# A two-layer graph network on one core: 41 sender chunks by rows in place of 30, byte addresses, and basis moves of two pairs

### What is the reference?

```python
# layer 0
h = features @ W_lin.T
basis = gaussian_smearing(edge_distances)                 # 50 values an edge
ef = shifted_softplus(basis @ Wf1 + bf1) @ Wf2 + bf2
messages = h[senders] * ef
agg = jax.ops.segment_sum(messages, receivers, num_segments=N_NODES)
x = _layernorm(x + shifted_softplus(agg @ Wm1 + bm1) @ Wm2 + bm2)
# layer 1
emb = _radial_embedding(edge_length)                      # 8 values an edge
w = (silu(silu(emb @ mlp_w0 + mlp_b0) @ mlp_w1 + mlp_b1) @ mlp_w2 + mlp_b2).reshape(-1, 4, MUL)
ss, vv = xs[senders], xv[senders]                         # rows of the "up" table
m0, m1 = w[:, 0] * ss, w[:, 1][:, :, None] * ss[:, :, None] * Y1[:, None, :]
m2, m3 = w[:, 2][:, :, None] * vv, w[:, 3] * (jnp.einsum('emc,ec->em', vv, Y1) / SQ3)
# then segment sums by receiver, an output product, the residual and a layer norm
```

### Which lines change?

The chunks that go by rows are 18 in layer 0 and 23 in layer 1 by the formula of `Rows` (41 in all), and their rows are fetched from the first pair on for the two series of SyncE. VectorE multiplies the sender numbers by the 512 bytes of a row once, and the queues address the table by bytes. A series loads up to 16 addresses with one load, where it was up to 7; ScalarE loads those of a pair at its first half and keeps them in registers. `basis` has four slots, one for each pair of halves, in place of two, the embedding of layer 1 is read into the same tile, and a basis load, an embedding store and an embedding load each move two pairs. The loops of the unsorted branch, which these inputs do not take, are unrolled to match (left out below).

```diff
+ROW_BYTES = 4 * P
 EDGES = 100000
...
     assert 7 < len(early)
     width = tiles * P + P
     all_windows = width // WINDOW
-    row_halves = [Rows(0, "sp", 3, 16, 22, 12, halves),
-                  Rows(0, "act", 2, 16, 32, 8, halves),
-                  Rows(1, "sp", 3, 16, 18, 15, halves),
-                  Rows(1, "act", 2, 16, 20, 13, halves)]
+    row_halves = [Rows(0, "sp", 3, 0, 16, 16, halves),
+                  Rows(0, "act", 2, 16, 26, 10, halves),
+                  Rows(1, "sp", 3, 0, 16, 16, halves),
+                  Rows(1, "act", 2, 0, 16, 16, halves)]
     assert chans == P and pairs <= P and all_windows % 2 == 0
 
     def sb(name, shape, dt=F32):
...
     onehot = sb("onehot", [P, 2, HALF_CHUNKS, WINDOW])
-    emb_in = sb("emb_in", [2 * BESSEL, 2, HALF])
+    emb_in = basis[0:2 * BESSEL]
     h1 = sb("h1", [P, 2, HALF])
...
 
         return HALF_CHUNKS if h.counter.eng is not None else real_chunks(h.rel)
 
-    def fetch_rows(eng, engine_type, r, table, some, k):
+    def load_places(engine_type, r, some, k):
 
         if len(some) == 0:
-            return
-        if some[0] == 0:
-            wait(eng, s_placed[r], k - 1)
+            return []
         pair, column = r.place(k)
-        for first in range(some[0], some[-1] + 1, 7):
-            now = range(first, min(first + 7, some[-1] + 1))
-            _, numbers_now = nc.values_load_multi_w_load_instructions(
-                src_i[pair:pair + 1, column + now[0]:column + now[-1] + 1],
-                engines=[engine_type], min_val=0, max_val=nodes - 1, skip_runtime_bounds_check_because="senders are nodes")
-            for i, number in zip(now, numbers_now):
-                eng.dma_start(by_rows[r.engine][i:i + 1, k % 2, :], table[bass.ds(number, 1), :])\
-                    .then_inc(d_by_rows[r][k % 2], 16)
+        _, places = nc.values_load_multi_w_load_instructions(
+            src_i[pair:pair + 1, column + some[0]:column + some[-1] + 1],
+            engines=[engine_type], min_val=0, max_val=(nodes - 1) * ROW_BYTES,
+            skip_runtime_bounds_check_because="senders are nodes")
+        return list(zip(some, places))
+
+    def fetch_rows(eng, r, table, rows_at, k):
+
+        flat = table.bitcast(U8).rearrange("(a n) c -> a (n c)", a=1)
+        for i, place in rows_at:
+            if i == 0:
+                wait(eng, s_placed[r], k - 1)
+            eng.dma_start(by_rows[r.engine][i:i + 1, k % 2, :].bitcast(U8),
+                          flat[:, bass.ds(place, ROW_BYTES)]).then_inc(d_by_rows[r][k % 2], 16)
 
     def early_at(n):
 
...
             sp.dma_start(bias3[part:part + 1, :, :], bparts[:, part, :])\
                 .then_inc(d_bparts, 16)
 
-        wt_halves = edge_weight.rearrange("(n e) -> n e", e=HALF)
+        wt_fours = edge_weight.rearrange("(m a s e) -> m s a e", a=2, s=2, e=HALF)
+        near_fours = near_dram.rearrange("(m a s) e -> m s a e", a=2, s=2)
+        emb_fours = emb_dram.rearrange("(m a) (s k) e -> m s k a e", a=2, s=2)
 
         def own_rows(layer, n, table):
 
...
                 if r.engine == "sp":
                     k, some = r.of_pair(n)
                     if n == r.start:
-                        sp.wait_ge(d_rows[0], 16)
+                        sp.wait_ge(s_places, 1)
                         if layer == 0:
                             for s in range(WIDE):
                                 sp.wait_ge(table0["stored"][s], stores_of(s))
                         else:
                             sp.wait_ge(s_table, 16 * len(units))
-                    fetch_rows(sp, mybir.EngineType.SP, r, table, some, k)
+                    fetch_rows(sp, r, table,
+                               load_places(mybir.EngineType.SP, r, some, k), k)
 
         def load_layer1_weights():
             sp.wait_ge(s_blocks, 1)
...
             sp.dma_start(W_out_in[0:MUL, 0, :], W_out0[0:MUL, :]).then_inc(d_up, 16)
             sp.dma_start(W_out_in[0:MUL, 1, :], W_out0[MUL:2 * MUL, :]).then_inc(d_up, 16)
 
-        def move_basis(h):
-            if h.parity:
+        def load_basis(m):
+
+            if m >= iterations:
                 return
-            g = h.pair_slot
-            b = h.before(2)
-            pair_b = b.pair()
-            read, stored = h.upto(3), h.uses(32, 1)
-            if h.real():
-                wait(sp, d_emb[g], stored)
-                wait(sp, L0["filt1"], read)
-                for s in range(2):
-                    first = s * SPREAD
-                    sp.dma_start(basis[first:first + RADIAL, g, :],
-                                 wt_halves[at(h.number(1, s), 1), :].broadcast_to([RADIAL, HALF]))\
-                        .then_inc(L0["r_in"][g], 16)
-                    sp.dma_start(basis[first + RADIAL:first + ROWS, g, :],
-                                 near_dram[at(h.number(1, s), 1), :].broadcast_to([BESSEL, HALF]))\
-                        .then_inc(L0["r_in"][g], 16)
-            if b.real():
-                g = b.pair_slot
-                wait(sp, L0["basis"], b.pair_upto())
-                for s in range(2):
-                    sp.dma_start(emb_dram[at(pair_b, 1), s * BESSEL:(s + 1) * BESSEL, :]
-                                 .rearrange("a k e -> (a k) e"),
-                                 basis[s * SPREAD + RADIAL:s * SPREAD + ROWS, g, :])\
-                        .then_inc(d_emb[g], 16)
-            if h.rel == 6:
-                load_layer1_weights()
-            if h.real():
-                own_rows(0, h.rel, h_dram)
+            q, slots = m % 2, slice(m % 2 * 2, m % 2 * 2 + 2)
+            wait(sp, d_emb[q], m // 2 * 32)
+            wait(sp, L0["filt1"], (m - 1) * SLOTS)
+            for s in range(2):
+                first = s * SPREAD
+                sp.dma_start(basis[first:first + RADIAL, slots, :],
+                             wt_fours[m, s].rearrange("(o a) e -> o a e", o=1)
+                             .broadcast_to([RADIAL, 2, HALF])).then_inc(L0["r_in"][q], 16)
+                sp.dma_start(basis[first + RADIAL:first + ROWS, slots, :],
+                             near_fours[m, s].rearrange("(o a) e -> o a e", o=1)
+                             .broadcast_to([BESSEL, 2, HALF])).then_inc(L0["r_in"][q], 16)
+
+        def store_embedding(m):
+
+            q, slots = m % 2, slice(m % 2 * 2, m % 2 * 2 + 2)
+            sp.wait_ge(L0["basis"], 2 * (m + 1))
+            for s in range(2):
+                sp.dma_start(emb_fours[m, s],
+                             basis[s * SPREAD + RADIAL:s * SPREAD + ROWS, slots, :])\
+                    .then_inc(d_emb[q], 16)
+
         sp.wait_ge(s_const, 8)
         sp.wait_ge(d_near, 16)
-        all_halves(iterations, move_basis, 2)
-
-        def load_embedding(h):
-            if h.parity:
+        load_basis(0)
+        load_basis(1)
+        for m in range(iterations):
+            store_embedding(m)
+            own_rows(0, m * SLOTS, h_dram)
+            load_basis(m + 2)
+            if m == 1:
+                load_layer1_weights()
+            own_rows(0, m * SLOTS + 2, h_dram)
+
+        def load_embedding(m):
+
+            if m >= iterations:
                 return
-            g = h.pair_slot
-            wait(sp, L1["filt1"], h.pair_upto(2))
-            sp.dma_start(emb_in[:, g, :],
-                         emb_dram[at(h.pair(), 1), :, :].rearrange("a k e -> (a k) e"))\
-                .then_inc(L1["r_in"][g], 16)
+            q, slots = m % 2, slice(m % 2 * 2, m % 2 * 2 + 2)
+            wait(sp, L1["filt1"], 2 * (m - 1))
+            sp.dma_start(emb_in[:, slots, :],
+                         emb_dram[2 * m:2 * m + 2].rearrange("a k e -> k a e"))\
+                .then_inc(L1["r_in"][q], 16)
 
         def store_units(some, ready, table, rows_of_unit, sem):
             for u in some:
...
         def out_rows(u):
             return x_sb[0:u.rows, u.rel * UNIT_TILES:u.rel * UNIT_TILES + u.tiles, :]
 
-        for s in range(2):
-            sp.wait_ge(d_emb[s], 32 * iterations)
-        for n in range(SLOTS):
-            load_embedding(Half(n, halves))
+        for q in range(2):
+            sp.wait_ge(d_emb[q], 32 * ((iterations + 1 - q) // 2))
+        sp.wait_ge(L0["filt1"], halves)
+        load_embedding(0)
+        load_embedding(1)
         store_units(units, s_rows, v_dram, table_rows, s_table)
-        for n in range(SLOTS, halves):
-            load_embedding(Half(n, halves))
-            if n % 2 == 0:
-                own_rows(1, n, v_dram)
+        for m in range(iterations):
+            own_rows(1, m * SLOTS, v_dram)
+            load_embedding(m + 2)
+            own_rows(1, m * SLOTS + 2, v_dram)
         store_units(units, s_done, out, out_rows, s_out)
         sp.wait_ge(s_out, 16 * len(units))
 
...
                 a.activation(sent[:, n % SLOTS, r.chunk, :], by_rows[r.engine][:, k % 2, :],
                              ACT.Copy).then_inc(s_placed[r], 1)
 
+        held = {}
+
         def own_rows(layer, h, table):
 
```

(57 more changed lines are left out.)

### What does the profiler show before the change?

How to read it: one execution, slowest core, us unless ns; L and a number is a source line. 1 busy time by engine, 2 the same in 40 slices (tenths; PEclk the granted TensorE clock), 3 DMA queues, 4 the chain that set the end, 5 groups by cost and what they waited for, 6 DMA issues and landing times.

```text
span 2005.2 us, 42268 instructions
## 1 busy us (share of the span) xinstructions
PE 1651.5 (82%) x10118; PEld 1227.6 (61%) x10118; DVE 1400.4 (70%) x3184; ACT 646.6 (32%) x981; POOL 1465.8 (73%) x1577
## 2 busy tenths in 40 slices
PE   4778777888788878788878888788888998889897
PEld 4666565666556656566645666566666666666666
DVE  4696555756566667666757767777777787877797
ACT  3554444444444444444351111121121121211221
POOL 5777777777777777777737777777777777777774
PEclk8787878878888888988879889999888888988898
DMA  7333332333333333323412222222222222222232
GB/s 196 106 81 83 83 82 82 82 82 82 87 83 82 82 82 81 83 81 83 123 40 57 59 59 59 59 59 59 58 59 59 58 59 59 59 58 59 57 100 56
DMA packets 106271, 151.22 MB, mean 75 GB/s; under 512 B 37308, under 2 KB 66406, under 8 KB 105918
## 3 DMA queue, kind: packets, MB, share of 16 engines
q0 software_dynamic: 49568, 100.88, 20.0%
q1 hardware_dynamic: 52784, 44.68, 7.6%
q10 hardware_dynamic: 3664, 2.87, 0.5%
HBM read 135.07 MB, written 13.21 MB: 74 GB/s over the span
## 4 chain that ended last, share of the span: by engine, by line
POOL 51%; issue 21%; SPq 17%; PE 5%; DVE 2%; DMA 2%; ACT 1%; ACTq 0%; DVEq 0%
POOL sent L565 51%; SPq L469 9%; SPq L465 7%; PE bank L991 1%; DMA sent<-up_table,senders 1%; SPq L686 1%; PE bank L1046 1%; PE bank L1052 0%; DMA radial_embedding<-basis 0%; DMA x_sb<-in_x 0%; PE bank L1064 0%; PE bank L1166 0%; PE bank L975 0%; PE bank L1080 0%; DMA basis<-near_lengths 0%
## 5 line engine op out<-in xcount | busy, mean ns | idle before, releaser
L565 POOL DMA_INDIRECT sent<-up_table,senders x765 | 721.8, 944 | 262.9 <-issue 229.7
L565 POOL DMA_INDIRECT sent<-h_table,senders x769 | 726.0, 944 | 255.8 <-issue 233.4
L991 PEld LDWEIGHTS bank<-onehot,msg 128*128 128x128 f32 x4692 | 635.3, 215 | 243.3 <-DVE msg L1420 126.3
L991 PE MATMUL bank<-onehot,msg 128*128 128x128 f32 x4692 | 714.5, 309 | 76.3 <-DVE msg L1420 76.1
L975 PE MATMUL bank<-Wf_sb,hid 128*128 128x128 f32 x1568 | 261.1, 319 | 170.7 <-DVE msg L1385 168.9
L975 PEld LDWEIGHTS bank<-Wf_sb,hid 128*128 128x128 f32 x1568 | 228.6, 224 | 196.8 <-DVE msg L1385 193.6
L1385 DVE TENSOR_TENSOR msg<-bank,sent 128x512 f32<-128x512 f32 x196 | 135.4, 691 | 291.5 <-issue 244.9
L1335 DVE TENSOR_TENSOR onehot<-relT,bank 128x512 f32<-128x512 f32 x392 | 265.7, 678 | 8.2 <-PE bank L991 7.9
L1401 DVE TENSOR_TENSOR dots<-sent,bank 128x384 f32<-128x384 f32 x196 | 108.6, 554 | 151.1 <-DMA sent<-up_table,senders 144.3
L796 ACT ACTIVATE soft<-soft 128x512 f32<-128x512 f32 x196 | 122.1, 623 | 219.3 <-DVE soft L1355 178.0
L1348 DVE TENSOR_TENSOR sums<-sums,bank 128x128 f32 (+1 forms) x392 | 135.6, 346 | 77.8 <-PE bank L991 71.2
(11 more groups left out here) (145 smaller groups left out, 1480.6 us busy)
## 6 DMA issues: line engine op xcount, KB each, us to landing
basis<-in_edge_weight SPq DMA_DIRECT2D x196, 100.0 KB
by_rows_sp<-up_table SPq DMA_DIRECT2D x1152, 0.5 KB
by_rows_sp<-h_table SPq DMA_DIRECT2D x1024, 0.5 KB
by_rows_act<-up_table ACTq DMA_DIRECT2D x1024, 0.5 KB
sent<-h_table,senders POOLq DMA_INDIRECT x769
sent<-up_table,senders POOLq DMA_INDIRECT x765
by_rows_act<-h_table ACTq DMA_DIRECT2D x640, 0.5 KB
basis<-near_lengths SPq DMA_DIRECT2D x196, 16.0 KB
```

Source lines behind the costliest of these rows:

```text
L565: pool.indirect_dma_start(sent[:, n % SLOTS, j, :], None, table, bass.IndirectOffsetOnAxis(pick, 0))\
L991: last = t_.matmul(ps[:, k, :], msg[:, p, j, k * P:(k + 1) * P], onehot[:, p, j, :], start=(j == 0), stop=(j == some - 1))
```

### How fast was the old version?

| | us |
|---|---|
| time, median of 3 runs (2007.43 to 2014.4) | 2009.49 |
| profiled execution, its own time | 2007.64 |
| its span | 2005.2 |
| PE busy | 1651.5 (82%) |
| GpSimd (POOL) busy | 1465.8 (73%) |
| VectorE (DVE) busy | 1400.4 (70%) |
| ScalarE (ACT) busy | 646.6 (32%) |

### What happened to the run time?

Run time went down by 0.78%.

The changed kernel takes 1994.47 us (median of 4 runs, 1992.08 to 1996.7) against 2009.41 us before: a ratio of 0.9922, 95% interval 0.990 to 0.9943, so 15 us less, between 11 and 20.

A forecast was written before the change was run, and what follows sets the result against it. The prediction took GpSimd's back-to-back gathers as the bound: from 2009.41 us, 13.7 us off for gathers, some 3 for stalls, about one added for the multiplication, giving 1995 us, 8 times in 10 between 1988 and 2014.

The forecast's parts named there:

- The number of gathers saved, 11: GpSimd, both layers: 11 gathers fewer by the formula of Rows, at 1.244 us each, 13.7 us off.
- Some 3 us of stalls may go, and the extra multiplication costs one: GpSimd's remaining stalls may lose some 3 us through more basis lead; VectorE's address multiplication ahead of the layers costs about one.
- A load of 16 takes about 2.9 us, and SyncE needs 9.4 us a pair of layer 0, just under GpSimd's 9.7: SyncE's queue, layer 0: rows 5.4 us, one load about 2.9, moves 1.05, together 9.4 a pair against GpSimd's 9.70.
- A row: SyncE's queue: a byte address drops about half of a row's register work, so 0.34 us where it took 0.42.
- If the register work stayed, near 2070 us: SyncE's queue, layer 0: a row keeps 0.42 us, a pair needs about 10.6 us, and the kernel ends near 2070 us.
- The six moves, now for two pairs, save 1.05 us of the queue's time a pair: SyncE's queue, layer 0: six moves of 0.35 us each now serve two pairs, so they take 1.05 us a pair.
- The danger: SyncE's queue, which fetches the rows, could become the limit: 16 rows in every pair, 9.4 us against GpSimd's 9.70.

### Why the forecast of 1995 us came out, and which of its steps were wrong

The main cause of the gain is the one that the prediction named: GpSimd issues its gathers back to back, 1.25 us each, and 12 fewer of them are 15 us. With the old 30 chunks by rows and everything else changed, the kernel took 2002.58 us; with 12 more gathers left out there, and no rows fetched in their place, it took 1985.58 us. By the ratios of both to the kernel before, which ran beside each of them, that is 16 us, some 1.3 to 1.4 us a gather. The second cause is the lighter queue of SyncE: the kernel with the old 30 chunks and everything else changed is 6 us under the kernel before, and in its trace GpSimd's stalls of 4.7 us are gone and the turn between the layers is 1.4 us shorter. So of the gain (14.9 us by the medians, 15.7 by the ratio) some 6 us are the queue's, and some 10 are the gathers' as the changed kernel has them.

That the 12 gathers bring 10 us there and 16 when nobody fetches their rows is not settled: the intervals of the two kernels just meet (0.990 to 0.9943 and 0.9876 to 0.9906). Their profiled executions are 11.0 us apart, and the spans between their first and last gathers show where: 5.2 us in the two layers, 2.0 in the turn and 4.1 behind the last gather. Of the 5.2 us, 4.2 are gathers that last 947 and 946 ns in place of 944, which no other kernel shows. The rows themselves cost layer 1 nothing: it takes 946.1 us with them fetched and the basis moved by one pair, 946.2 with them fetched by node numbers, and 946.2 with nobody fetching them. Why the gathers and the tail of that one execution are longer stays open.

The steps one by one:

- *The number of gathers saved, 11.* Wrong: it is 12. ScalarE's series of layer 1 starts at the first half and makes 12 chunks; the 11 in the count are what the formula gives for a start at the 16th. The term is 15.0 us, not 13.7.
- *Some 3 us of stalls may go, and the extra multiplication costs one.* The stalls were mis-sized: 6 us came from the queue. The multiplication took 0.67 us and did not reach GpSimd: its first gather stands at 38.33 us, against 38.26 before. The first basis load moved by 1.05 us (41.63 to 42.68).
- *A load of 16 takes about 2.9 us, and SyncE needs 9.4 us a pair of layer 0, just under GpSimd's 9.7.* The load was mis-sized: SyncE's loads of 16 took 1.1 to 1.5 us, 1.25 in the middle. The step scaled a load of seven, 1.72 us, up by its length. That one did not start at a multiple of four addresses; in the kernel before, SyncE's loads of seven that did took 1.1 to 1.4 us and the others 1.7 to 2.0. All loads of 16 start at a multiple of four. With 5.2 us for the rows and 1.05 for the moves a pair needs 7.6 us, and SyncE waits 159 us for the basis in layer 0, where it waited 14.5 before. A row was sized rightly: 0.34 us forecast, 0.32 measured.
- *If the register work stayed, near 2070 us.* Wrong by the same load: with node numbers in place of byte addresses a pair needed 9.2 us and not 10.6, and the kernel took 1997.56 us. The row's 0.42 us was right, with 0.40 measured.
- *The six moves, now for two pairs, save 1.05 us of the queue's time a pair.* True as a sum, and beside the point. With moves of one pair, two slots and the loop of the kernel before, the steady need is some 8.8 us, also under 9.7, yet the kernel took 2013.91 us: GpSimd stalled 8 and 12 us within the first 70 us of layer 0, where rows and weight loads stand ahead of the next basis. What the step failed to see is that a queue can be short on average and late at the start. The four slots, the moves of two pairs and the basis of four pairs loaded ahead of the first rows are worth some 20 us together, as lead; that run undid all of them, so their shares are not known. The first of the two stalls could perhaps be had back with two slots, by loading the second pair's basis before the first rows; neither that nor a later start of the rows was tried.

So the forecast met the result with both of its terms too small: 13.7 + 3 - 1 us were forecast, while the runs price the gathers at 16 and the queue at 6, together 22, of which the changed kernel shows 15. The missing part is the comparison that was left unsettled above. That the sum landed on 1995 us is therefore partly luck: its terms were some 6 us too small, and the changed kernel shows some 7 us less than the runs price. The danger was sought in the wrong place. The parts that the gain hangs on are the cheap loads (2013.44 us with loads of 7, 7 and 2, where SyncE needs 9.7 us a pair, as much as GpSimd) and the lead at the start of layer 0. With node numbers in place of the byte addresses the kernel was 3 us slower by the medians and 6 by the ratios, and the intervals overlap (0.9929 to 0.9971 against 0.990 to 0.9943). With byte addresses, long loads and the moves of two pairs all undone and the 42 chunks kept, the kernel takes 2489.13 us.

The Trainium skill, page "DMA: Bandwidth & Descriptors", section "Issuing engines are not separate DMA queues", says that starting DMAs from several engines saves only the time of the sequencers, which is usually small beside the DMA. The trace agrees with the first half: a gather taken from GpSimd saves GpSimd's own 1.25 us. For rows of 512 bytes the sequencer's time is the largest term of the queue that takes over: 0.32 us a row, 5.2 of the 7.6 us that SyncE needs a pair.

### What carries over to other kernels?

Where one engine issues back to back, an instruction taken from it is worth its period, busy time plus issue, until a queue that takes the work over needs as long per round as the engine does: set both sums side by side, with the register loads in them. Price a register load by its length and by where it starts, from a load of the same kind. An average below the limit is not enough. Look at the first rounds, where the queue has no lead and one-time loads stand in it, and let what the other engines wait for be loaded ahead of it, with the slots to hold it.

### What did the runs show of the hardware?

What a load of registers costs hangs on where it starts as much as on its length. These are the middle values on the queues of SyncE and ScalarE over the kernels here. Loads that start at a multiple of four numbers took 0.49 us for four, 0.74 to 0.80 for eight, 1.03 for twelve and 1.22 to 1.25 for sixteen; those of seven took 1.2 us and those of fifteen 1.6. Loads that start elsewhere took 1.3 to 1.4 us for five, 1.5 to 1.8 for seven, 2.4 for ten, 3.1 for thirteen and 3.4 for fifteen. Why this is so, no run shows. A single number took 0.54 us on SyncE wherever it stood. The Trainium skill, page "DMA: Bandwidth & Descriptors", section "Latency and other measured facts", has a floor of some 600 ns for a `tensor_load`; the 0.49 and 0.54 us lie a little under it.

A DMA of one row costs its queue 0.42 us with two steps of register arithmetic ahead of it and 0.32 us with one, of which the issue is 0.23. GpSimd's gather of 128 rows kept its 943 to 947 ns and its 0.30 us of issue in every kernel, whatever the other two queues were doing.
